# Attention recurrence and mixture of experts on one core: a block pipeline two turns deep, and silu by ScalarE in the shared units

**Profile.** One profiled execution on the slowest core, in us unless ns is written; L12 is line 12 of the kernel. 1 busy time (PEld: TensorE's weight loads), 2 busy tenths in 40 slices (PEclk: granted clock), 3 DMA queues, 4 the chain that ended last, 5 costly groups with the idle time before them and its releaser, 6 DMA issues.

```text
span 407.8 us, 6393 instructions
## 1 busy us (share of the span) xinstructions
PE 310.1 (76%) x1460; PEld 230.2 (56%) x1461; DVE 197.7 (48%) x593; ACT 160.5 (39%) x461; POOL 224.2 (55%) x217
## 2 busy tenths in 40 slices
PE   0311386796795787889999999999999999999000
PEld 0211354484474565667777777777777777776000
DVE  6699999999999558412222222212222222221055
ACT  3623346241331322245544445544555444554000
POOL 4202222277177277762877887786666666667600
PEclk9999998899599799999999999999999999999655
DMA  7997985022023023734768777776766667654598
GB/s 228 307 308 222 304 276 178 27 97 98 11 99 112 0 111 112 219 111 96 132 125 134 134 138 137 129 139 113 116 110 107 106 106 108 107 63 51 55 322 305
DMA packets 41875, 57.65 MB, mean 141 GB/s; under 512 B 4807, under 2 KB 37703, under 8 KB 41167
## 3 DMA queue, kind: packets, MB, share of 16 engines
q1 hardware_dynamic: 24463, 33.78, 29.3%
q0 software_dynamic: 15216, 21.55, 28.7%
q10 hardware_dynamic: 2176, 2.10, 1.5%
HBM read 29.18 MB, written 28.23 MB: 141 GB/s over the span
## 4 chain that ended last, share of the span: by engine, by line
PE 58%; DVE 28%; DMA 6%; issue 3%; ACT 3%; SPq 1%; POOL 0%; DVEq 0%; POOLq 0%; ACTq 0%
PE bank L670 43%; DVE den L951 6%; PE bank L675 5%; PE bank L664 4%; PE bank L724 3%; DMA acc_rows<-y_rows,row_ids 3%; DMA acc_in<-acc_rows 2%; DVE stats L840 2%; DVE bb L932 2%; DVE h L909 1%; DVE den L942 1%; DVE aa L935 1%; DVE num L955 1%; DVE num L947 1%; DVE base L918 1%
## 5 line engine op out<-in xcount | busy, mean ns | idle before, releaser
L524 POOL DMA_INDIRECT acc_rows<-y_rows,row_ids x79 | 123.2, 1559 | 60.6 <-DMA acc_rows<-y_rows,row_ids 21.9
L670 PE MATMUL bank<-w_raw,x_r 128*128 x316 | 106.7, 460 | 0.0
L513 POOL DMA_INDIRECT expert_rows<-rows_x,posi x64 | 64.2, 1002 | 43.4 <-DVE posi L1061 25.2
L1151 DVE COPY row_ids<-g_rows 128x1 int32 (+1 forms) x79 | 12.2, 154 | 151.6 <-ACT h L638 151.6
L670 PE MATMUL bank<-w_raw,h_r 88*128 x316 | 81.5, 380 | 0.1
L670 PEld LDWEIGHTS bank<-w_raw,h_r 88*128 88x128 f32 x316 | 59.7, 190 | 20.7 <-issue 0.5
L670 PEld LDWEIGHTS bank<-w_raw,x_r 128*128 128x128 f32 x316 | 53.8, 190 | 17.0 <-issue 0.3
L670 PE MATMUL bank<-w_raw,s_x 128*128 128x352 f32 x128 | 50.8, 524 | 2.2 <-DVE h L912 2.2
L638 ACT ACTIVATE h<-bank 128x176 f32<-128x176 f32 x79 | 25.1, 318 | 61.5 <-PE bank L670 61.5
L644 ACT ACTIVATE h_r<-bank 88x256 f32<-88x256 f32 x79 | 30.0, 380 | 37.3 <-PE bank L675 37.3
L675 PE MATMUL bank<-ident,h 128*88 128x128 f32 x222 | 42.8, 273 | 0.0
(11 more groups left out here) (153 smaller groups left out, 312.2 us busy)
## 6 DMA issues: line engine op xcount, KB each, us to landing
g_rows<-expert_rows SPq DMA_DIRECT2D x79, 136.5 KB, 2.7
acc_rows<-zero SPq DMA_DIRECT2D x2, 2176.0 KB, 24.6
acc_in<-acc_rows SPq DMA_DIRECT2D x8, 512.0 KB, 8.4
w_raw<-in_w_dram SPq DMA_DIRECT2D x3, 1056.0 KB
w_raw<-in_w_dram SPq DMA_DIRECT2D x1, 2112.0 KB
x_in<-in_x_dram SPq DMA_DIRECT2D x4, 512.0 KB, 8.4
v_in<-in_ctx_dram SPq DMA_DIRECT2D x4, 512.0 KB, 9.8
out_dram<-base ACTq DMA_DIRECT2D x8, 256.0 KB, 3.3
```

The costliest lines, as they stand in the source:

```text
L513: pool.indirect_dma_start(region, bass.IndirectOffsetOnAxis(ap=posi[:, g, at:at + 1].bitcast(U32), axis=0), rows_x[:, g % 2, b], None).the ...
L524: pool.indirect_dma_start(acc_dram[i % 2], bass.IndirectOffsetOnAxis(ap=row_ids[:, i:i + 1].bitcast(U32), axis=0), y_rows[:, i % YR, :], N ...
L670: m = pe.matmul(out_, left(c), right(c), start=(c == 0), stop=(c == 1))
```

**Old kernel.**

| | before |
|---|---|
| median of 3 runs | 408.9 us (408.72 to 415.05) |
| profiled execution | 409.83 us, its span 407.8 us |
| PE busy | 310.1 us (76%) |
| DVE busy | 197.7 us (48%) |
| ACT busy | 160.5 us (39%) |
| POOL busy | 224.2 us (55%) |
| chain that ended last | PE 58%, DVE 28%, DMA 6%, issue 3%, ACT 3% |

**Reference program.**

```python
x = x + wkv(time_decay, time_first, layernorm(x), ctx)           # (16, 128, 256)
xt = layernorm(x).reshape(2048, 256)
scores = softmax(xt @ Wg.T)                                       # 16 experts in 4 groups
# the 2 best groups by their best score, then the 4 best experts in them -> combine (2048, 16)
h = silu(einsum('td,eid->eti', xt, W1)) * einsum('td,eid->eti', xt, W3)   # I = 176
y = einsum('etd,te->td', einsum('eti,edi->etd', h, W2), combine)
z = silu(xt @ Ws1.T) * (xt @ Ws3.T) @ Ws2.T                       # shared, 2 * 176
out = x + y + z
```

**Modification.** The block pipeline is cut: TensorE makes the second product of block i - 2 and transposes h of block i - 1 in turn i, ScalarE's copies follow (y rows of block i - 2, then h of block i - 1), and the loop ends two turns sooner. In the shared units ScalarE computes silu in place of tanh(x/2), one VectorE operation goes, the factor 0.5 goes, and so does the small silu that stood ahead of the routed blocks.

```diff
@@ run_blocks
-            END = BLK + 4
+            END = BLK + 2
@@ ScalarE, first part
-                        act.activation(h[:, n % 4], pk[4 + n % 2][:, 0:I], ACT.Tanh, scale=0.5).then_inc(FF["s", "silu_ready"], 1)
+                        act.activation(h[:, n % 4], pk[4 + n % 2][:, 0:I], ACT.Silu).then_inc(FF["s", "silu_ready"], 1)
@@
-            act.wait_ge(comb_ready, G)
-            act.activation(tmax[:, 0:1], tsum[:, 0:1], ACT.Silu)
-
@@ ScalarE, turn
                 if has(2):
-                    act.wait_ge(FF["r", "hT_ready"], i - 1)
-                    need(act, FF["r", "y_ready"], i - 3)
-                    act.activation(h_r[0:IH, u % 2].rearrange("p c t -> p (c t)"), HT[u % 2][0:IH, 0:2 * P],
+                    act.wait_ge(FF["r", "y_ready"], i - 1)
+                    j = u - 2
+                    need(act, scattered[j % YR], 16 * ((i - 2) // YR if m is None else m + j // YR))
+                    act.activation(y_rows[:, j % YR], YB[u % 2][:, 0:C], ACT.Copy).then_inc(y_staged, 1)
+                if has(1):
+                    act.wait_ge(FF["r", "hT_ready"], i)
+                    need(act, FF["r", "y_ready"], i - 2)
+                    act.activation(h_r[0:IH, (u + 1) % 2].rearrange("p c t -> p (c t)"), HT[(u + 1) % 2][0:IH, 0:2 * P],
                                    ACT.Copy).then_inc(FF["r", "hhi_ready"], 1)
-                if has(4):
-                    act.wait_ge(FF["r", "y_ready"], i - 3)
-                    j = u - 4
-                    need(act, scattered[j % YR], 16 * ((i - 4) // YR if m is None else m + j // YR))
-                    act.activation(y_rows[:, j % YR], YB[u % 2][:, 0:C], ACT.Copy).then_inc(y_staged, 1)
@@ TensorE, turn
-                if has(4):
+                if has(2):
                     slot = slots["second"][n]
-                    pe.wait_ge(FF["r", "hhi_ready"], i - 3)
-                    need(pe, y_staged, i - 5)
+                    pe.wait_ge(FF["r", "hhi_ready"], i - 1)
+                    need(pe, y_staged, i - 3)
                     products(YB[u % 2][:, 0:C], lambda c: h_r[0:IH, u % 2, c], lambda c: w2_raw[0:IH, ds(slot, 1), c]
                              ).then_inc(FF["r", "y_ready"], 1)
-                if has(2):
-                    pe.wait_ge(FF["r", "h_ready"], i - 1)
-                    need(pe, FF["r", "hhi_ready"], i - 3)
-                    h_turn("r", (u + 2) % 4, HT[u % 2])
+                if has(1):
+                    pe.wait_ge(FF["r", "h_ready"], i)
+                    need(pe, FF["r", "hhi_ready"], i - 2)
+                    h_turn("r", (u + 3) % 4, HT[(u + 1) % 2])
@@ VectorE, ffn
-                    dve.scalar_tensor_tensor(h[:, u % 4], h[:, u % 4], 1.0, bank[:, 0:I], ALU.add, ALU.mult).then_inc(gated, 1)
-                if 0 <= u < UNITS:
-                    dve.wait_ge(gated, u + 1)
                     dve.tensor_tensor(h[:, u % 4], h[:, u % 4], bank[:, I:2 * I], ALU.mult).then_inc(FF["s", "h_ready"], 1)
@@ VectorE, add_z
-                dve.scalar_tensor_tensor(base[:, t], pk[1][:, 0:C], 0.5, base[:, t], ALU.mult, ALU.add).then_inc(z_added, 1)
+                dve.tensor_tensor(base[:, t], pk[1][:, 0:C], base[:, t], ALU.add).then_inc(z_added, 1)
```

More of the change, by code:

```diff
@@ L226, in xattn_moe_kernel @@
                 FF[kind, what] = sem(f"{kind}_{what}")
-        logits_ready, z_added, gated = sem("logits_ready"), sem("z_added"), sem("gated")
+        logits_ready, z_added = sem("logits_ready"), sem("z_added")
         vstep = sem("vstep")
@@ L779, in head @@
                 count = UN if m is not None else 1
-                for stage, at in (("first", i), ("second", i - 4)):
+                for stage, at in (("first", i), ("second", i - 2)):
                     if m is None and not 0 <= at < BLK:
```

**Outcome.** Change in run time: +5.5%.

| | before | after |
|---|---|---|
| median | 408.81 us (407.12 to 415.05, 6 runs) | 431.87 us (431.06 to 434.15, 6 runs) |
| span of the profiled execution | 407.8 us | 429.3 us |
| first product of block 0 starts | 179.78 us | 174.66 us |
| last copy of y rows starts | 376.56 us | 405.57 us |
| last scatter starts | 384.86 us | 407.31 us |

The kernel is slower: ratio 1.055, 95% interval 1.0512 to 1.0588. The first part ends 5.1 us sooner, and the routed blocks take 34.1 us longer from their first product to their last copy of y rows (230.9 in place of 196.8 us).

The account below looks back on a forecast made before the run. It took VectorE as the limit from 48 to 134 us, then TensorE and a separate scatter chain in the routed blocks. 408.9 - 7.2 - 0.5 + 1 - 4 = about 398.2 us, 394 to 403 with 8 in 10.

Parts of the forecast that it names:

- Silu in the shared units: Shared units: one VectorE operation removed, 7.2 us and 0.5 us off, against 1 us for more table loads.
- 7.2 us off VectorE: Between 48 and 134 us, where VectorE is the limit: 20 shared units lose one operation, 0.36 us each.
- 0.5 us later on: The other 12 shared units, where TensorE and hand-offs set the pace: 0.5 us gained.
- 1 us back for eight more table loads: ScalarE: exp between silus adds some 8 loads of 1.28 us, mostly where it waits anyway; 1 us lost.
- Two turns less "take no product away": Routed blocks, TensorE full from 186 to 376 us: the shorter pipeline leaves its products as they are.
- TensorE's "end moves by little": Routed blocks: the end of TensorE's full stretch, at 376 us, hardly moves; no size given.
- Scatters sooner, tail 4 us shorter: Routed blocks: first y row about 4 us sooner, end lag shrinks as much, closing loads, additions, stores follow; 4 us gained.
- The other side that it named as strongest: Table loads delay VectorE or TensorE, 10 us, and TensorE's end binds the last scatter: 409 to 412 us; within 2% had 0.25.

**Why the prediction was wrong.**

It said 398.2 us, faster; the kernel takes 431.87 us, ratio 1.055 (1.0512 to 1.0588). Each round of the loop (eight turns) begins with two register loads on TensorE's sequencer: the numbers of the weight slots that its eight first and its eight second products use. The main cause, shown by two runs: with two turns in place of four, the second of these loads starts at block i - 2 in place of i - 4, where i is a multiple of eight and an entry has 4 bytes. That start is no longer a multiple of 16 bytes, and the load takes 2.1 to 2.5 us in place of 0.6 to 0.8. With only this start moved back, the changed kernel took 407.56 us; with both loads of the kernel before moved one slot off, that kernel took 421.45 us, beside 410.07 for the kernel before.

- **Silu in the shared units: right in its sum, not in each term.** The prediction took 7.2 us off VectorE, 0.5 us later on, and 1 us back for eight more table loads, 6.7 us in all. With this part alone the kernel took 402.18 us where the one before took 409.58, 7.4 us less. The eight extra loads are there, 1.28 us each. But VectorE's waits from 48 to 134 us rose from 0.7 to 5.7 us, 4.3 of them for silu's results, so the 1 us was too little there. The routed blocks still began 6.1 us sooner (173.64 in place of 179.78 us). What made up for the waits was not separated, and that the sum came out is in part luck. The Trainium skill says of exp and tanh (ScalarE: Activation LUTs, Table sets) that they share a set, and that a function of another set costs a load; this trace agrees, at 1.283 us a load.
- **Two turns less "take no product away", TensorE's "end moves by little": the step that failed.** No product was added, but TensorE's stream from the first product to the last copy of y rows grew from 196.8 to 230.9 us. At each of the eight seams, where one round ends and the next begins, it stood idle for 2.0 to 2.5 us, 17.6 us together, and ran one turn behind it at a granted clock near 0.54, of which 1.00 is 2.4 GHz; a round took 23.8 to 24.4 us, not 19.9. The prediction counted the engine's rows and left out its sequencer, whose loads the page of the profile doesn't count as busy. In the kernel before they were there and hidden.
- **Why depth matters to a load.** The sequencer runs ahead of TensorE, and how far depends on the depth. With two turns it began the loads 1.1 us before TensorE ran dry, with three turns 2.0 us, with four 3.3 us (the kernel before with both loads moved). Four turns hide two loads of 0.6 us: with 32 slots loaded in place of 16 that kernel took 409.74 us and had no gap. Three turns, where the load is slow as well, took 415.15 us with gaps of 1.1 to 1.7 us and no low clock behind them. So the short lead uncovers the load, and the start of the load makes it long. Of the 29.7 us that lie between the changed kernel and silu alone, the start is worth 24.3 (431.87 against 407.56). The rest is what loads of normal length cost behind the short lead: with one slot loaded for each product in its own turn, the two-turn kernel took 402.3 us.
- **Scatters sooner, tail 4 us shorter: the lag shrank, the end gained almost nothing.** The prediction took the scatters for a chain of their own, at 2.50 us a step, that starts and so ends sooner. But a turn of TensorE takes 2.49 us. The first copy of y rows came 5.9 us after the first product, before 8.9; the last scatter started 1.7 us after the last copy, before 8.3. But the copy itself came 29.0 us later. Even without the gaps (two slots loaded in each turn) TensorE's stream took 200.7 us in place of 196.8 with silu alone, partly in two waits of 0.6 us for the copy of h at the end, and the last scatter started 202.5 us after the first product in place of 203.1. In that trace the scatters waited for y rows 24 times and for a landing 10 times, so the rows set much of their pace. That kernel's 402.3 us is 4.1 above the forecast, about what the sum had counted for the tail.
- **The other side that it named as strongest** was table loads in front of every silu and exp that another engine waits for, and a last scatter bound by TensorE's end; then nothing would be gained, 409 to 412 us. The first half did not carry the outcome: the silu part alone is faster. The second half came true: with one slot loaded for each product in its own turn, and so without the gaps, the last scatter still started only 1.8 us behind the last copy of y rows. A rival it didn't name is the loop's branch. The Trainium skill says that a taken branch can stall the instruction fetch (Runtime: NRT & Kernel Launch, Instruction fetch mechanics); here the same loop with its loads spread lost 0.3 us on average at a seam, which bounds what the branch costs TensorE there.

Not settled: why a load from another start is slower. VectorE's sequencer shows the same from block i - 1, 1.9 to 2.3 us, in the kernel before and after alike. That the low clock follows the longer gaps is read from the traces and was not tried by itself.

**What to carry to other kernels.**

A software pipeline's depth is more than its fill and its drain: it is also the work that an engine still has queued while its sequencer loads registers (a lead of 3.3 us here with four turns, 1.1 us with two). Before a pipeline is made shorter, look at the seam of the loop, list what the sequencer does there, and time it; where a change shifts the index of a load of several registers, check where the load now starts. Loading each turn's values in that turn hid the work here with two turns.

**What the runs showed of the hardware.**

- A load of eight consecutive 4-byte registers from SBUF took 0.59 to 1.03 us on TensorE's sequencer from a start that is a multiple of 16 bytes, and 1.9 to 2.5 us from starts 4, 8 and 12 bytes off. On VectorE's sequencer it was seen from 12 bytes off alone, 1.9 to 2.3 us. On TensorE's, a load of one register mostly took 0.3 us (up to 0.8), of two from 8 bytes off 0.53 to 0.75 us.
- TensorE's granted clock fell to about half behind idle gaps of 2.21 us (0.54 over the next 3.65 us), and stayed at 1.00 behind one of 1.29 us and one of 1.68 us (both with three turns). In the four-turn kernel with both loads moved it was 0.66 over the 3.7 us behind the longest gap, 1.89 us. At the eight seams of the kernel after, gap and low clock together cost about 4.1 us each (rounds of 24.0 us in place of 19.9).
